# A second PSUM bank for the transform product in the turns, one bank for a turn's logits, and an input load issued ahead of a store

## The diff under test

The transform product of the odd tiles from tile 35 on goes to bank 5, that of the even ones stays in bank 1; the product of tile t now waits for the bias of tile t - 2 instead of t - 1. Bank 5 was the second bank of the logits: the logits of the one or two row tiles of a turn now lie side by side in bank 4, and ScalarE copies them with one instruction. In SyncE's queue the loads of tile 37 are issued ahead of the store of lead 34, not behind it.

```diff
--- before.py
+++ after.py
@@ -121,7 +121,7 @@
         wg_raw = sb("wg_raw", [P, C, NE])
         wg_sum = sb("wg_sum", [P, 3, NE])
         wg_c = sb("wg_c", [P, C, NE])
-        lg = sb("lg", [P, 4, NE])
+        lg = sb("lg", [P, 3, 2, NE])
         best = sb("best", [P, 2, GROUP, 8])
         best_i = sb("best_i", [P, 2, GROUP, 8], U32)
         lower = sb("lower", [P, GROUP])
@@ -226,8 +226,13 @@
         bank = [ctx.enter_context(nc.psum_tensor(f"bank{i}", [P, D], F32)) for i in range(8)]
         p_gate, p_trans = bank[0], bank[1]
         p_sumT, p_msg = bank[2:4], bank[4:6]
-        p_x1T, p_lg, p_rank, p_mean = bank[2:4], bank[4:6], bank[6], bank[7]
+        p_x1T, p_lg, p_rank, p_mean = bank[2:4], bank[4], bank[6], bank[7]
         p_setup = bank[7]
+
+        def p_trans_of(t):
+
+            return bank[5] if t >= LEADS and t % 2 == 1 else p_trans
+
         p_class, p_meta = bank[6], bank[7]
         p_pageT, p_z, p_hT, p_y = bank[0:2], bank[2:4], bank[4:6], bank[6:8]
 
@@ -483,6 +488,7 @@
                                  page_meta[0:112, :].unsqueeze(1).to_broadcast([112, NCLS * CAP_PAGES // 112, BLANK])
                                  ).then_inc(blanked, 16)
             store_lead(LEADS - 2)
+            load_tile(LEADS + 2)
             store_lead(LEADS - 1)
 
             def load_mix(b):
@@ -504,7 +510,7 @@
                 sp.dma_start(out[u * P:(u + 1) * P, :], x1[b % X1_RING][:, :]).then_inc(x1_st[b % X1_RING], 16)
 
             for i in range(LAST_TURN):
-                if LEADS + i + 2 < TILES:
+                if i > 0 and LEADS + i + 2 < TILES:
                     load_tile(LEADS + i + 2)
                 if i == 1:
                     sp.wait_ge(added, 16 * EDGE_TILES)
@@ -867,10 +873,15 @@
                 after(act_e, lg_ps, b - 1)
                 nc.scalar.activation(x1T[b % 2][:, :, :], chunked(p_x1T[b % 2]), ACT.Copy).then_inc(x1T_sb, 1)
 
-            def logits_copy(b):
-                act_e.wait_ge(lg_ps, b + 1)
-                after(act_e, best_i_rdy, b - 3)
-                nc.scalar.activation(lg[:, b % 4, :], p_lg[b % 2][:, 0:NE], ACT.Copy).then_inc(lg_sb, 1)
+            def logits_copy(i):
+
+                bs = mixed_in(i)
+                if bs:
+                    n = len(bs)
+                    act_e.wait_ge(lg_ps, bs[-1] + 1)
+                    after(act_e, best_i_rdy, len([b for now in range(i - 2) for b in mixed_in(now)]))
+                    nc.scalar.activation(lg[:, i % 3, 0:n, :], p_lg[:, 0:n * NE].rearrange("p (n e) -> p n e", e=NE),
+                                         ACT.Copy).then_inc(lg_sb, n)
 
             def shares(g):
 
@@ -882,8 +893,7 @@
 
             for i in range(LAST_TURN):
                 t = LEADS + i
-                for b in mixed_in(i - 2):
-                    logits_copy(b)
+                logits_copy(i - 2)
                 if t < TILES:
                     xT_high(t + 1)
                 for b in mixed_in(i - 1):
@@ -1037,7 +1047,7 @@
                 else:
                     dve.wait_ge(base_rdy, t - 2)
                     dve.wait_ge(diff_rdy, t - 2 - LEADS)
-                nc.vector.scalar_tensor_tensor(trans[t % 3][:, :], p_trans[:, :], a_rs[t % 2][:, :],
+                nc.vector.scalar_tensor_tensor(trans[t % 3][:, :], p_trans_of(t)[:, :], a_rs[t % 2][:, :],
                                                b2_all[:, :], ALU.mult, ALU.add).then_inc(trans_sb, 1)
 
             def ahead(t):
@@ -1212,10 +1222,12 @@
             def best_of(b):
                 g, j = divmod(b, GROUP)
                 q = g % 2
+                i = next(i for i in range(TURNS + 1) if b in mixed_in(i))
+                logit = lg[:, i % 3, mixed_in(i).index(b), :]
                 dve.wait_ge(lg_sb, b + 1)
-                nc.vector.max(best[:, q, j, :], lg[:, b % 4, :]).then_inc(best_rdy, 1)
+                nc.vector.max(best[:, q, j, :], logit).then_inc(best_rdy, 1)
                 dve.wait_ge(best_rdy, b + 1)
-                nc.vector.max_index(best_i[:, q, j, :], best[:, q, j, :], lg[:, b % 4, :]).then_inc(best_i_rdy, 1)
+                nc.vector.max_index(best_i[:, q, j, :], best[:, q, j, :], logit).then_inc(best_i_rdy, 1)
 
             def classes(g):
 
@@ -1388,8 +1400,8 @@
                 product(p_gate[:, :], xTp[t % 2], w3p).then_inc(gate_ps, 1)
 
             def trans_product(t):
-                after(pe, trans_sb, t)
-                product(p_trans[:, :], xTp[t % 2], w2p).then_inc(trans_ps, 1)
+                after(pe, trans_sb, t - 1 if t >= LEADS else t)
+                product(p_trans_of(t)[:, :], xTp[t % 2], w2p).then_inc(trans_ps, 1)
 
             def column_means(w, ps, chunk):
                 pe.wait_ge(w_sum, CENTRED.index(w) + 1)
@@ -1450,13 +1462,15 @@
                 after(pe, x1T_sb, b - 1)
                 transposed(p_x1T[b % 2], x1[b % X1_RING]).then_inc(x1T_ps, 1)
 
-            def logits(b):
-                pe.wait_ge(x1T_sb, b + 1)
-                after(pe, lg_sb, b - 1)
-                for c in range(C):
-                    last = nc.tensor.matmul(p_lg[b % 2][:, 0:NE], x1T[b % 2][:, c, :], wg_c[:, c, :],
-                                            start=c == 0, stop=c == C - 1)
-                last.then_inc(lg_ps, 1)
+            def logits(i):
+
+                for j, b in enumerate(mixed_in(i)):
+                    pe.wait_ge(x1T_sb, b + 1)
+                    after(pe, lg_sb, b - j)
+                    for c in range(C):
+                        last = nc.tensor.matmul(p_lg[:, j * NE:(j + 1) * NE], x1T[b % 2][:, c, :], wg_c[:, c, :],
+                                                start=c == 0, stop=c == C - 1)
+                    last.then_inc(lg_ps, 1)
 
             def ranks(g):
 
@@ -1485,8 +1499,7 @@
                     x1_transpose(b)
                 if t < TILES:
                     trans_product(t)
-                for b in mixed_in(i - 1):
-                    logits(b)
+                logits(i - 1)
                 if i in MEAN_IN:
                     w = MEAN_IN[i]
                     after(pe, w_centred, CENTRED.index(w) - CENTRED.index(WVA))
```

## The program it belongs to

```python
def gnn(x):                                   # x is the layernorm of the (10000, 512) input
    support = x @ w1
    trans = x @ w2 + b2
    gate = sigmoid(x @ w3 + b3)
    msgs = support[edge_col] * edge_val[:, None]        # 5000 edges
    agg = segment_sum(msgs, edge_row, num_segments=n)
    out = relu(agg + b1)
    return trans + gate * (out - trans)

def ffn(x):                                   # x is the layernorm of x1
    gate_logits = einsum('bsd,de->bse', x, Wg)          # 8 experts
    topv, topi = top_k(gate_logits, 2)
    ...
    for e in range(8):
        h = silu(x @ W[e]) * (x @ V[e])                 # hidden width 64
        y = y + gw[..., e:e + 1] * (h @ W2[e])
    return y

x1 = x + gnn(layernorm(x))
out = x1 + ffn(layernorm(x1))
```

## Baseline

| | before |
|---|---|
| median of 3 runs | 1231.99 us |
| the profiled execution | 1228.06 us |
| its span | 1226.3 us |
| PE busy | 1110.7 us, 91% |
| DVE busy | 913.6 us, 74% |
| POOL busy | 897.1 us, 73% |
| ACT busy | 617.8 us, 50% |

### One profiled run, no edit

One profiled execution on the slowest core, in us unless ns is written; L12 is line 12 of the kernel. 1 busy time (PEld: TensorE's weight loads), 2 busy tenths in 40 slices (PEclk: granted clock), 3 DMA queues, 4 the chain that ended last, 5 costly groups with the idle time before them and its releaser, 6 DMA issues. The chain is left out here.

```text
span 1226.3 us, 23609 instructions
## 1 busy us (share of the span) xinstructions
PE 1110.7 (91%) x6486; PEld 953.9 (78%) x6486; DVE 913.6 (74%) x2165; ACT 617.8 (50%) x1539; POOL 897.1 (73%) x1007
## 2 busy tenths in 40 slices
PE   4898989999999799888899999962999999999997
PEld 2687877777788688777778787761999999999996
DVE  6568588788886588878988887852777777777775
ACT  2333343333333275566565656550566666666664
POOL 1867377677766568969898898885587877777775
PEclk9899999999999899999999999975999999999999
DMA  8999967767675786766667676611577777777620
GB/s 294 342 389 370 286 156 174 158 155 163 164 169 115 232 281 199 218 205 208 203 196 224 205 224 198 215 62 53 98 135 136 134 137 140 138 141 139 99 29 1
DMA packets 115323, 220.27 MB, mean 180 GB/s; under 512 B 21322, under 2 KB 26442, under 8 KB 115200
## 3 DMA queue, kind: packets, MB, share of 16 engines
q1 hardware_dynamic: 79520, 155.95, 38.7%
q0 software_dynamic: 35680, 62.81, 28.3%
HBM read 129.79 MB, written 103.05 MB: 190 GB/s over the span
## 5 line engine op out<-in xcount | busy, mean ns | idle before, releaser
L1377 PE MATMUL bank<-w_hi,xT_hi 128*128 128x512 f32 x624 | 259.5, 416 | 33.2 <-DVE trans L1040 26.5
L1377 PE MATMUL bank<-w_hi,xT_lo 128*128 128x512 f32 x624 | 250.9, 402 | 0.0
L1377 PE MATMUL bank<-w_lo,xT_hi 128*128 128x512 f32 x624 | 250.5, 401 | 0.0
L1535 PE MATMUL bank<-wV_parts,pageT_hi 128*128 x848 | 212.0, 340 | 1.8 <-DVE pageT_lo L959 1.8
L747 POOL DMA_INDIRECT out_rows<-page_out,row_of x106 | 168.9, 1593 | 60.6 <-issue 43.5
L1537 PE MATMUL bank<-wV_parts,pageT_lo 128*128 x848 | 189.3, 223 | 0.0
L1377 PEld LDWEIGHTS bank<-w_hi,xT_hi 128*128 128x128 f32 x624 | 121.2, 194 | 63.5 <-DVE trans L1040 30.3
L1537 PEld LDWEIGHTS bank<-wV_parts,pageT_lo 128*128 128x128 f32 x848 | 163.7, 193 | 0.0
L1535 PEld LDWEIGHTS bank<-wV_parts,pageT_hi 128*128 128x128 f32 x848 | 161.0, 190 | 2.2 <-issue 2.2
L735 POOL DMA_INDIRECT page_x<-out_rows,row_of x106 | 113.7, 1072 | 40.4 <-issue 30.3
L1377 PEld LDWEIGHTS bank<-w_hi,xT_lo 128*128 128x128 f32 x624 | 121.4, 195 | 27.4
(11 more groups left out here) (189 smaller groups left out, 2794.8 us busy)
## 6 DMA issues: line engine op xcount, KB each, us to landing
agg<-b_all SPq DMA_DIRECT2D x20, 1024.0 KB, 7.0
xT_in<-in_xT SPq DMA_DIRECT2D x79, 256.0 KB, 4.1
x_in<-in_x SPq DMA_DIRECT2D x79, 256.0 KB, 3.9
agg_in<-agg SPq DMA_DIRECT2D x79, 256.0 KB, 4.6
out_rows<-x SPq DMA_DIRECT2D x79, 256.0 KB, 5.1
lead_rows<-base_gate SPq DMA_DIRECT2D x35, 512.0 KB, 4.2
lead_in<-lead_rows SPq DMA_DIRECT2D x35, 512.0 KB, 5.7
slots<-page_meta SPq DMA_DIRECT2D x1, 4480.0 KB, 23.0
```

The lines of the kernel that those rows point to most:

```text
L1377: last = nc.tensor.matmul(ps, a[:, c, :], b[:, c, :], start=n == 0, stop=n == len(terms) - 1)
L1535: nc.tensor.matmul(out_hi_lo, hi[:, c, :], weights[:, bass.ds(pair[e] * 2 * P, 2 * P)], start=c == 0, stop=False)
```

## A guess before measuring

The prediction took TensorE to set the pace in the turns, VectorE close behind. Gains of 4 + 5 = 9 us, less 1 for the stages behind, gave 1231.99 - 8 = 1224.0 us; range 1216 to 1230 in 8 cases of 10.

## On the chip

New time over old: 0.9951, so close to no change.

| | before | after |
|---|---|---|
| median of 18 runs | 1231.78 us | 1224.99 us |
| ratio after / before | | 0.9951, 95% interval 0.9939 to 0.9963 |
| the profiled execution | 1228.06 us | 1226.42 us |
| its span | 1226.3 us | 1224.7 us |
| PE / DVE / POOL busy | 1110.7 / 913.6 / 897.1 us | 1105.8 / 904.4 / 901.6 us |

The kernel became faster by 0.49%, about 6.0 us (0.0049 x 1231.78). The profiled execution of the kernel before lies 3.7 us under its median and that of the kernel after 1.4 us above, so the two spans differ by only 1.6 us; stretches inside the traces tell more than their ends.

What follows compares the result with a forecast made beforehand.

Steps and rivals of the forecast that it cites:

- the first term: Passage from edges to turns: tile 37's input loaded some 6 us sooner, VectorE stalling again one turn later; 4 us gained.
- the second: Turns: the second transform bank removes TensorE's 14.8 us wait, much returns at the gate bias; a third, 5 us, gained.
- a part that was priced at nothing: Turns, ScalarE: one copy of logits less in a turn, on an engine with slack, worth nothing.
- The step on ScalarE: Turns: one copy of logits less in a turn is on an engine with slack, and worth nothing.
- The step on the second transform bank: Turns, 440 to 790 us: TensorE's 14.8 us wait for the transform bias goes; a third, 5 us, stays gained.
- the prediction's first sentence: Turns: TensorE sets the pace, with VectorE close behind it; the change acts at two places.
- The prediction's way to the other side: Turns and queue: clashes only shift, the wait returns whole at the gate bank, new transfer order costs; 1235 us, slower 0.05.
- The step on the passage: Passage from edges to turns: tile 37's load issued some 6 us sooner, a later stall returning part; 4 us, clock's share included.

## Afterwards

### Why the prediction was right in its total and wrong in its parts

**The total.** Forecast were 1224.0 us and a gain of 8 us, in two terms: 4 us at the passage from edges to turns and 5 us from the second bank of the transform product, less 1. Measured were 1224.99 us, ratio 0.9951 (0.9939 to 0.9963), a gain of 6.0 us by the ratio. Direction and range held, and the gain came to three quarters of the forecast. But that the total came so near is luck: the first term was too large, the second shows nothing in the traces, and a part that was priced at nothing brought the largest part of what came, and so made good for both.

**The main cause.** The largest part of the gain, in the traces 2.8 of 4.3 us, comes from a race of two engines decided by 0.06 us. ScalarE's variance starts GpSimd's root and add on one side, and ScalarE's logits copy and high part and then VectorE's low part on the other. In the kernel before, in a turn with two copies of logits, the add began at 451.76 us and the low part at 451.80; the low part took 1.80 us, where it takes 0.69 if it begins first. With one copy ScalarE reaches the high part 0.06 us sooner, VectorE begins first in 12 more of the 37 low parts, and those take 0.69 us. From 440 to 790 us the low parts took 44.3 us before and 31.0 after, and the turns (from the gate sigmoid of tile 39 to that of tile 78) 366.1 us before and 363.3 after. Two runs show it from both sides. With only ScalarE's two copies moved behind the high part, and nothing else of the change, the low parts took 31.1 us, the turns 363.2 us and the kernel 1228.53 us (ratio 0.9980, 0.9968 to 0.9992). With the whole change but two copies instead of one, they took 44.3 us, 366.5 us and 1228.95 us (0.9987, 0.9973 to 1.0001). By these runs the order of the two engines is worth 0.20% alone and 0.36% beside the rest, of 0.49%. The low parts gave back 13.3 us and the turns became only 2.8 us shorter because VectorE's busy time in the turns fell by no more than 5.4 us (311.2 to 305.8): others of its operations grew, above all the cast of the slot numbers, 12.9 to 16.9 us.

The Trainium skill states this contention in the page "SBUF — State Buffer", section "Who interferes with whom": a VectorE instruction with two SBUF inputs contends with a GpSimd instruction that reads SBUF, and "Issue order, not op shape, decides who blocks." The traces agree: 0.69 us first and 1.80 us second for the same operation.

**The step on ScalarE failed.** The prediction said that one copy of logits less in a turn "is on an engine with slack, and worth nothing". ScalarE was busy for 50% of the span, but the copy stood in the chain from its variance to VectorE's low part, for which VectorE waited 33.2 us in the turns; that row was at hand and was used only to explain why VectorE was late. The wait itself did not shrink (35.2 us after); what the earlier high part changed was which engine went first behind it. With the logits part alone, both transform products in one bank and the load as before, the kernel took 1228.03 us (ratio 0.9975, 0.9964 to 0.9987): about half of the whole 0.49%.

**The step on the second transform bank failed.** Of TensorE's 14.8 us of waiting for the transform bias a third, 5 us, was counted as gained. The wait did go, and from before to after others grew by as much: at the gate bias (3.6 us before, 8.9 after), as forecast, and, which was not, at the mixed rows from GpSimd (4.9 before, 14.7 after), together 15.1 us more. Two kernels that differ in the second bank alone show it more exactly. With the logits part alone the wait for the bias was 16.9 us and the turns took 363.2 us; with the second bank added, 363.9 us. There TensorE stood idle 5.7 us less (30.7 and 25.0 us), but it was busy 6.4 us longer, at a granted clock of 0.95 and not 0.98. A second pair, the load moved alone and the whole change with two copies, in which the logits' bank differs besides, gave 366.8 and 366.5 us (0.9990 and 0.9987). In the times the second bank is not clear of noise: 0.9963 (0.9949 to 0.9977) with it and 0.9975 (0.9964 to 0.9987) without it. Under this step lay the prediction's first sentence, that TensorE sets the pace in the turns, and it failed: over the five kernels with short low parts TensorE's busy time in the turns ranged from 330.7 to 338.9 us and the turns only from 363.2 to 364.1. They went with VectorE's busy time, which the bank does not change (306.5 and 306.6 us). The prediction's way to the other side, that the wait returns at the gate, was thus near to what happened, but the 1235 us at its end were not.

**The step on the passage had the right mechanism and too large a size.** The load of tile 37, issued ahead of the last lead's store, cut VectorE's stall from 9.28 to 3.20 us, and one turn later, at tile 38's input, a stall of 1.82 us grew to 7.70, as forecast: 11.1 us in both before, 10.9 after. The 1.5 us by which the passage did shrink (41.5 to 40.0) are those of VectorE's wait for TensorE's transform products, 4.7 us before and 3.2 after. Counted were 4 us of gain. With the load moved alone the passage took 39.4 us instead of 41.5, the way to the last tile's gate 1.4 us less, and the kernel 1230.17 us (0.9990, 0.9979 to 1.0002). The term was mis-sized because the second stall was taken to be short. Tile 38's input followed a 512 KB store and 1 MB of weights in the queue and came 6.1 us after its issue; with the weights issued behind it this was 3.8 us, the stall 3.36 us and the passage 35.3 us. So in that one trace it was the weights that had made it long; what the store adds is not shown, and the time was only about 1 us under that of the whole change. TensorE's clock, of which a share of the 4 us was to come, gave back little: after 7.33 us of idling in the kernel after, the granted clock was 0.50, the lower of its two levels (1.2 and not 2.4 GHz), as in the kernel before after 7.78 us of idling. Matmuls then began every 0.43 us and not every 0.23, 7 of them after and 13 before, so the clock is worth about 1.2 us of TensorE's time by an estimate (6 x 0.20), and no run shows whether the passage got that.

**What stays open.** From the transform bias of lead 34 to the last tile's gate the traces give 4.3 us (407.6 less 403.3), the times 6.0. That bias itself stands anywhere from 395.63 to 403.55 us in the eight traces, though nothing ahead of it was changed, so the remaining 1.7 us cannot be located in single profiles. Whether the lower clock cost the second bank its gain, or there was none to be had behind VectorE, is argued from the turns above and not tried. Nor is it settled why the weights issued later brought 3.9 us in the trace and only about 1 us in the times.

### What to carry to other kernels

Before a change to an engine with slack is priced at nothing, follow its instruction to what it releases: here a copy that held the next instruction up by 0.06 us decided whether VectorE or GpSimd went first, and VectorE's operation took 1.8 us instead of 0.7 when it came second. If the mean of an operation is well above its shortest form (1.07 against 0.69 us), look in the timeline for what begins just ahead of it, and try the order on the feeding engine first; moving two lines there gained 0.20%, where the whole change gained 0.49%. A bank that removed a wait gained nothing here, as the turns went with the busy time of another engine.

### What the runs showed of the hardware

- The two-input operation of VectorE on 128x512 float32 took 0.69 us when it began first and 1.80 us when GpSimd's add had begun 0.04 us ahead; that add took 1.29 us when first and 1.83 us when VectorE had begun 0.02 us ahead. The costs are not equal: VectorE loses 1.11 us, GpSimd 0.54 us. In this kernel the turns are shorter with VectorE first (363.2 us against 366.1).
- In eight traces, one of each kernel, such races fell in one of two ways: the turns took 366.1 to 366.8 us with the low parts at 44.3 to 44.5 us, or 363.2 to 364.1 us with 31.0 to 31.9 us, and nothing between.
- Two copies of logits took ScalarE 0.22 us together, one took 0.16: the second costs the operation behind it 0.06 us.
- With the second transform bank TensorE idled 5.7 us less in the turns and was busy 6.4 us longer, at a granted clock of 0.95 and not 0.98: a shorter wait did not show as time gained.
